# Two cross-attention layers on eight cores: first tile and Wq loaded by chunks, 13 identity matmuls in place of 50, all calls in a new order

## The edit

- x of the first tile comes in four DMAs of 256 KB in place of two of 512 KB, and so does Wq. Each chunk has its own semaphore; the host lays the arrays out to fit.
- The DMAs are issued in another order.
- The queries of the first tile are taken chunk by chunk over four banks.
- `warm_up` is called for 13 identity matmuls in two places, in place of 50 in nine places.
- The lists of calls of all five engines and the table `RINGS` are ordered anew. No formula of a call is changed.

```diff
-            def load_x(t, half):
-                rows = slice((2 * t + half) * P, (2 * t + half + 1) * P)
-                sp.dma_start(XF[:, t, half * C // 2:(half + 1) * C // 2, :],
-                             xt[rows, :].rearrange("p (c n) -> p c n", n=T)).then_inc(x_in[t][half], 16)
+            def load_x0(c):
+                sp.dma_start(XF[:, 0, c, :], x0t[c * P:(c + 1) * P, :]).then_inc(x_in[0][c], 16)
+
+            def load_x1(half):
+                sp.dma_start(XF[:, 1, half * C // 2:(half + 1) * C // 2, :],
+                             x1t[half * P:(half + 1) * P, :].rearrange("p (c n) -> p c n", n=T)).then_inc(x_in[1][half], 16)
+
+            def load_wq(c):
+                sp.dma_start(stage["wq"][:, c, :], wq[c * P:(c + 1) * P, :]).then_inc(weight_in["wq"][c], 16)
...
SyncE:
+            load_x0(1)
+            load_x0(0)
             load_vectors()
+            for n in range(2):
+                load_wq(n)
+            load_masks()
             load_context()
-            load_masks()
-            load_x(0, 0)
-            load_weight("wq", 0)
-            load_x(0, 1)
             for n in range(2):
                 load_weight("wk", n)
-            load_weight("wq", 1)
+            for n in range(2, 4):
+                load_x0(n)
+            load_wq(2)
             load_weight("wv", 0)
+            load_wq(3)
+            load_small("small_q")
+            load_small("small_o")
+            load_weight("wv", 1)
             load_small("small_k")
-            load_weight("wv", 1)
-            load_x(1, 1)
-            load_small("small_o")
+            load_x1(0)
+            spread_blocks0()
+            load_x1(1)
             load_small("small_v")
+            spread_keys0(0)
             load_weight("wo", 1)
-            load_x(1, 0)
-            spread_blocks0()
-            load_weight("w1", 0)
-            load_weight("wo", 0)
-            load_small("small_q")
-            for n in range(2):
+            for n in range(1, 3):
                 spread_keys0(n)
-            load_weight("w2", 0)
-            load_weight("w1", 1)
-            spread_keys0(2)
             for n in range(3):
                 stack0(0, n)
+            load_weight("w1", 1)
             stack_max0(0)
...
VectorE:
+            scale_gains()
+            x_lo(0, 0)
+            weight_lo("wq", 0)
+            x_lo(0, 1)
             count_keys()
-            x_lo(0, 0)
-            scale_gains()
-            mask_columns()
-            x_lo(0, 1)
-            for n in range(2):
-                weight_lo("wq", n)
+            weight_lo("wq", 1)
             mean_context()
             for n in range(4):
                 weight_lo("wk", n)
...
TensorE:
-            warm_up(22)
+            warm_up(12)
+            query(0, 0, 0)
+            for n in range(2, 4):
+                query(0, n, 0)
+            query(0, 1, 0)
             context_sums()
-            for n in range(2):
-                query(0, 0, n)
-            warm_up(4)
-            query(0, 3, 0)
-            for n in range(2):
-                query(0, 2, n)
+            query(0, 0, 1)
+            query(0, 2, 1)
+            query(0, 1, 1)
             context_spread()
+            query(0, 3, 1)
             for n in range(4):
                 keys_of(n)
+            warm_up(1)
...
-            warm_up(5)
-            max_unit(1, 11)
+            for n in range(7, 9):
+                max_unit(1, n)
+            query(1, 3, 1)
+            for n in range(9, 11):
+                max_unit(1, n)
             scores(0, 0, 0)
-            for n in range(12, 14):
+            for n in range(11, 14):
                 max_unit(1, n)
-            warm_up(4)
+            scores(0, 0, 1)
+            query(1, 3, 2)
             for n in range(14, 17):
                 max_unit(1, n)
-            for n in range(1, 4):
+            for n in range(2, 4):
                 scores(0, 0, n)
-            for n in range(17, 19):
-                max_unit(1, n)
-            warm_up(3)
-            for n in range(19, 22):
+            max_unit(1, 17)
+            query(1, 3, 3)
+            for n in range(18, 22):
                 max_unit(1, n)
```

More of the change, by code:

```diff
@@ L278, in build @@
         lo_done = {n: sem(f"{n}_lo") for n in WEIGHTS + SMALLS}
-        x_in = [[sem(f"x{t}_half{half}_in") for half in range(2)] for t in range(NT)]
+        x_in = [[sem(f"x0_chunk{c}_in") for c in range(C)], [sem(f"x1_half{half}_in") for half in range(2)]]
         small_in = {n: sem(f"{n}_in") for n in SMALLS}
-        weight_in = {n: [sem(f"{n}_half{half}_in") for half in range(2)] for n in WEIGHTS}
+        weight_in = {n: [sem(f"{n}_part{k}_in") for k in range(C if n == "wq" else 2)] for n in WEIGHTS}
         gains_ready, small_q_ready = sem("gains_ready"), sem("small_q_ready")
@@ L577, in _ @@
                 q_lo(0, n)
-            for n in range(3):
+            for n in range(2):
                 x_lo(1, n)
@@ L884, in _ @@
             o_evac(1, 3)
-            exps1(0, 0, 4)
-            for n in range(4):
+            for n in range(5):
                 exps1(0, 0, n)
@@ L889, in _ @@
                 exps1(0, 1, n)
-            o_hi(1, 1)
+            weight_hi("w2", 2)
             exps1(0, 1, 4)
-            for n in range(2, 4):
+            for n in range(1, 4):
                 o_hi(1, n)
             o1_hi(0)
+            weight_hi("w2", 3)
             y_sq(1, 0)
@@ L897, in _ @@
                 y_hi(1, n)
-            for n in range(1, 3):
+            for n in range(1, 4):
                 y_sq(1, n)
[L900 to L906, removed]
+            for n in range(2, 4):
+                y_hi(1, n)
+            for n in range(4):
                 x_split(0, n)
@@ L909, in _ @@
             q1_hi(1)
-            for n in range(3):
+            for n in range(2):
                 hidden(0, n)
             neg_max1(1)
-            hidden(0, 3)
+            for n in range(2, 4):
+                hidden(0, n)
+            exps1(1, 0, 4)
             for n in range(4):
                 exps1(1, 0, n)
-            for n in range(4):
+            for n in range(5):
                 exps1(1, 1, n)
-            for n in range(2):
-                exps1(1, n, 4)
             o1_hi(1)
@@ L1178, in _ @@
                 weight_lo("wk", n)
[L1179 to L1193 removed]
+            for n in range(2, 4):
+                x_lo(0, n)
@@ L1194, in _ @@
+            context_scales()
+            for n in range(2):
+                keys_scaled(n)
+            weight_lo("wq", 2)
+            for n in range(2, 4):
+                keys_scaled(n)
+            fill_masked()
+            mean_x(0)
+            weight_lo("wq", 3)
+            weight_lo("wv", 0)
+            keys_lo()
+            for n in range(1, 3):
+                weight_lo("wv", n)
+            q_scaled(0, 0)
+            weight_lo("wv", 3)
+            for n in range(1, 4):
                 q_scaled(0, n)
-            for n in range(12):
+            for n in range(11):
@@ L1196, in _ @@
                 maxima(0, n)
-            small_lo("small_v")
-            for n in range(12, 16):
-                maxima(0, n)
+            mask_columns()
             value_rows_rest()
-            for n in range(16, 27):
+            for n in range(11, 26):
                 maxima(0, n)
             mean_x(1)
-            small_lo("small_q")
-            maxima(0, 27)
-            value_rows1()
-            for n in range(28, 32):
-                maxima(0, n)
-            small_lo("small_o")
@@ L1210, in _ @@
-            q_scaled(1, 0)
-            weight_lo("wo", 0)
-            for n in range(1, 3):
-                q_scaled(1, n)
-            for n in range(2):
+            maxima(0, 26)
+            small_lo("small_o")
+            small_lo("small_v")
+            for n in range(27, 32):
+                maxima(0, n)
+            for n in range(2):
+                q_scaled(1, n)
+            small_lo("small_k")
+            for n in range(3):
+                maxima(1, n)
+            small_lo("small_q")
@@ L1215, in _ @@
+            for n in range(3, 7):
                 maxima(1, n)
-            small_lo("small_k")
-            for n in range(2, 11):
+            q_scaled(1, 2)
+            for n in range(7, 18):
                 maxima(1, n)
             q_scaled(1, 3)
-            for n in range(11, 24):
+            for n in range(18, 30):
                 maxima(1, n)
             max_rows()
-            for n in range(24, 27):
-                maxima(1, n)
             for n in range(2):
-                weight_lo("w1", n)
@@ L1227, in _ @@
-            for n in range(27, 29):
-                maxima(1, n)
-            for n in range(1, 3):
                 weight_lo("wo", n)
-            for n in range(29, 31):
-                maxima(1, n)
+            maxima(1, 30)
             for n in range(2, 4):
-                weight_lo("w1", n)
-            key1_lo()
-            maxima(1, 31)
-            weight_lo("wo", 3)
```

(188 more changed lines are left out.)

368 lines of the change are left out of this document (180 added, 188 removed).

## The program it belongs to

```python
# layer 0: 16 heads of 32
q_norm, c_norm = rmsnorm(query, g_q), rmsnorm(context, g_c)
Q, K, V = q_norm @ Wq, c_norm @ Wk, c_norm @ Wv        # split into heads
attn = softmax(where(context_mask, Q @ K.T * scale, -inf))
x = rmsnorm(query + (attn @ V) @ Wo, g_out)
# layer 1: 8 heads of 16, keys and values from the same context
attn = softmax((x @ W_q) @ (ctx @ W_k).T * scale)
X = x + (attn @ (ctx @ W_v)) @ W_o
h = relu(X @ w1.T + b1)
return h @ w2.T + b2 + X
```

## Baseline

| | before |
|---|---|
| median of 3 runs (lowest to highest) | 203.12 us (201.69 to 206.4) |
| the profiled execution, time | 203.5 us |
| its span on the slowest core (core 7) | 201.8 us |
| spans of the eight cores | 197.5 to 201.8 us |
| TensorE busy, matmul | 187.1 us (93%) |
| VectorE busy | 149.2 us (74%) |
| ScalarE busy | 103.2 us (51%) |
| GpSimd busy | 60.5 us (30%) |
| chain that ended last: TensorE / SyncE's queue / VectorE / DMA | 56% / 18% / 9% / 6% |
| identity matmuls of `warm_up` (100 passes), busy | 16.1 us |

### Profiler output for the unedited kernel

How to read it: one execution, slowest core, us unless ns; L and a number is a source line. 1 busy time by engine, 2 the same in 40 slices (tenths; PEclk the granted TensorE clock), 3 DMA queues, 4 the chain that set the end, 5 groups by cost and what they waited for, 6 DMA issues and landing times.

```text
span 201.8 us, 3435 instructions; the slowest of 8 cores (197.5 to 201.8 us)
## 1 busy us (share of the span) xinstructions
PE 187.1 (93%) x1282; PEld 93.9 (47%) x1282; DVE 149.2 (74%) x284; ACT 103.2 (51%) x187; POOL 60.5 (30%) x69
## 2 busy tenths in 40 slices
PE   5969999979969999999799999999979999999993
PEld 5946857637437442444343323344525433434441
DVE  6478999766967999957137989899999736584422
ACT  2577167861147574645683869277343590324500
POOL 4334207876041300440720011615760000072000
PEclk9997999999999999999999999999999999999999
DMA  4999917769700000481401100000001000021122
GB/s 79 289 322 308 339 58 135 197 187 234 139 3 0 3 0 0 108 205 36 129 12 33 46 5 0 3 2 0 0 20 52 11 0 0 0 93 69 51 104 104
DMA packets 12245, 17.04 MB, mean 84 GB/s; under 512 B 4116, under 2 KB 8516, under 8 KB 12228
## 3 DMA queue, kind: packets, MB, share of 16 engines
q1 hardware_dynamic: 12228, 16.81, 29.8%
HBM read 9.78 MB, written 2.10 MB: 59 GB/s over the span
## 4 chain that ended last, share of the span: by engine, by line
PE 56%; SPq 18%; DVE 9%; DMA 6%; issue 4%; ACT 3%; POOL 2%; ACTq 0%; DVEq 0%; POOLq 0%
PE bank L1334 28%; SPq L405 8%; SPq L380 4%; PE bank L1482 3%; PE bank L1471 3%; DMA XF<-xt 3%; PE bank L1508 3%; PE bank L1356 2%; PE bank L1490 2%; PE bank L1551 2%; PE bank L1448 2%; PE bank L1589 2%; PE bank L1568 2%; DMA Qst<-Qs 2%; DVE W L944 2%
## 5 line engine op out<-in xcount | busy, mean ns | idle before, releaser
L1063 DVE TENSOR_REDUCE mx<-bank 128x2 f32<-128x308 f32 x64 | 26.5, 469 | 7.0 <-PE bank L1448 6.8
L1334 PE MATMUL bank<-AT,WQ 128*128 128x512 f16 x108 | 26.5, 388 | 1.7 <-DVE WQ L944 1.7
L1334 PE MATMUL bank<-HS,W 128*128 128x512 f16 x96 | 21.7, 379 | 0.0
L1334 PE MATMUL bank<-AO,WO 128*128 128x512 f16 x96 | 21.4, 379 | 0.0
L545 POOL TENSOR_TENSOR AO<-Ou,AO 128x512 f16<-128x512 f32 x8 | 9.6, 1214 | 39.2 <-ACT AO L717 39.2
L553 POOL TENSOR_TENSOR XF<-XF,vectors 128x512 f32<-128x512 f32 x8 | 10.5, 1334 | 28.8 <-DVE AT L1155 28.8
L690 ACT ACTIVATE Pr<-bank 128x512 f32<-128x512 f32 x32 | 16.9, 621 | 4.3 <-PE bank L1471 4.3
L1356 PE MATMUL bank<-ident 128*128 128x128 f32 x100 | 16.1, 323 | 2.5 <-POOL quad L507 2.5
L1356 PEld LDWEIGHTS bank<-ident 128*128 128x128 f32 x100 | 15.4, 236 | 3.3 <-POOL quad L507 2.5
L1334 PEld LDWEIGHTS bank<-AT,WQ 128*128 128x128 f16 x108 | 10.5, 102 | 12.9 <-DVE AT L1052 2.1
L1448 PE MATMUL bank<-Kblk,Qs 128*128 128x308 f16 x64 | 12.7, 295 | 3.4 <-ACT V L630 1.5
(11 more groups left out here) (178 smaller groups left out, 347.7 us busy)
## 6 DMA issues: line engine op xcount, KB each, us to landing
Qst<-Qs SPq DMA_DIRECT2D x24, 128.0 KB, 3.4
XF<-xt SPq DMA_DIRECT2D x4, 512.0 KB, 11.4
out<-outb SPq DMA_DIRECT2D x8, 256.0 KB, 2.0
Ou<-wq SPq DMA_DIRECT2D x2, 512.0 KB, 9.6
Pr<-wk SPq DMA_DIRECT2D x2, 512.0 KB, 10.3
Pr<-wv SPq DMA_DIRECT2D x2, 512.0 KB, 13.2
AO<-wo SPq DMA_DIRECT2D x2, 512.0 KB, 11.3
XS<-w1t SPq DMA_DIRECT2D x2, 512.0 KB, 6.3
```

What stands on the lines that cost most here:

```text
L1063: dve.tensor_reduce(mx[:, s, 4 * m + 2 * half:4 * m + 2 * half + 2], bank("f", f, f"m{n}")[:, 0:UNIT].rearrange("p (h k) -> p h k", h=2), ...
L1334: ins = pe.matmul(dst, lhs(p, c), rhs(q, c), start=c == 0 and n == 0, stop=c == chunks - 1 and n == len(PASSES) - 1)
```

## Measured

The kernel now needs 4.0% less time.

The changed kernel takes 195.12 us (median of 4 runs), the kernel before 202.96 us in the same comparison. The ratio is 0.960, with a 95% interval of 0.952 to 0.968: about 8 us, or 4%, are gone. The profiled execution took 193.92 us; its cores' spans are 187.0 to 192.2 us, and the slowest is core 6 (before: core 7).

What follows compares the result with a forecast made beforehand. Where the change acts first, the kernel was taken as bound by the loads and what is made of them. The terms 2.8 + 1.5 + 0.5 = 4.8 us off 203.1 us gave 198.3 us, range 194.5 to 202.8 us.

Steps and rivals of the forecast that it cites:

- The head: Start of the kernel: first query some 4.5 us sooner, spreading of keys and queries 2.5 to 3 us sooner; 2.8 us counted.
- The first warm-up: Identity matmuls at 2.50 to 10.10 us: they run in idle time, so cutting 44 passes to 24 gives nothing.
- The later fillers: Identity matmuls between 62 and 67 us: 2.87 us on the chain, 1.5 us counted, as VectorE's maxima are close behind.
- The new order later: Later calls reordered, with layer 1's weights moved behind the urgent queue entries: 0.5 us off.
- The way to the other side: First 60 us: TensorE pauses more, clock falls, bank order adds waits; net 4 us lost, about 207.5 us; over 2% slower 0.10.

## Looking back

### Why the prediction was right, and where it was wrong

The forecast was 198.3 us, with 194.5 to 202.8 as range; the measured 195.1 us lies inside, on the way that was forecast, but 3 us below. The sum had three terms, 2.8 us for the earlier head, 1.5 us for the fillers and 0.5 us for the new order later. The first came out, the other two were far too small, and the time lies inside only because the range was 8 us wide.

**Main cause.** The 8 us come from the first 80 us, in three pieces of nearly the same size in the profiled executions. First, the keys can be spread 2.8 us sooner, as the first tile and Wq are loaded ahead of the context and by chunks: with only the first loads in the old order the spread came 4.8 us later in the median (28.80 against 23.99 us), with halves of 512 KB in place of chunks 4.2 us later. Second, from that spread to the first split of the second tile's queries 2.8 us came off (26.2 to 23.4). Third, from there to the last scores of the first tile 3.0 us came off, and here the four combinations were measured, on cores at full clock: old order with fillers (identity matmuls that nobody reads) 25.66 us, old order without them 25.27, new order with them 25.32, new order without them 22.65. So neither does it alone. In the old order TensorE waits for other engines once the fillers are gone (2.2 us on one core), and VectorE is busy for 22.6 us of the 25.27; in the new order VectorE has some 2.4 us less there and real matmuls stand where TensorE would wait, but the fillers take up what that frees. In whole kernels: the old order without its later fillers took 1.003 of the time of before (0.999 to 1.008), the new order with all 50 fillers 0.988 (0.983 to 0.992), and the change as made 0.960 (0.952 to 0.968). About 5.6 of the 8 us thus hang on the absence of 37 fillers in the new order, the ten at the head among them, and the rest is what order and loads give with the fillers in.

**The head: right in its size, with a wrong term.** The first query was to start some 4.5 us sooner and the spreading of the keys 2.5 to 3 us. It was 4.5 us (13.43 to 8.97) and 2.8 us (27.15 to 24.33). The second number was made of 1.5 us for less data ahead of Wk and 1.2 us for two splits of x that VectorE would no longer have ahead of the keys. The lists don't have the 1.2 us: both orders have two splits of x ahead of the context's means, and the new one has two more ahead of the scaling of the keys, with one split of Wq and one of Wv less. So that the sum met 2.8 us is in part luck. Not foreseen was how steep this place is. With the first loads in the old order the first query was only 1.8 us later on the slowest core, but the spread 6.0 us; with halves of 512 KB the medians were 2.0 and 4.2 us. On six of eight cores in each of these runs TensorE fell to the lower of its two levels, 1.2 in place of 2.4 GHz (granted clock 0.50), behind pauses of 2.2 to 4.4 us; the cores that kept it had paused for 1.2 to 2.4 us. With 20 fillers in place of 12 ahead of the late data the clock stayed at 1.00 on all eight cores up to the spread, and the spread came 3.3 us sooner, of which 0.6 us is an earlier first query and the rest the clock. The page "TensorE: Matmul & The Clock Gate" of the Trainium skill says in its Part 1 that the throttled clock is the default state and that activity releases it; the windows agree, with 1.00 behind the longer warm-up and 0.50 behind the pause.

**The first warm-up: wrong.** It was said that cutting its 44 passes to 24 gives nothing. That was read from the old order, in which TensorE still waited after them. In the new one data is there at 8 to 9 us, and with 44 passes the warm-up ran to 9.90 us on the slowest core and held up the first query; the median start moved from 8.30 to 9.62 us and the spread by 0.9 us.

**The later fillers: mis-sized.** 2.87 us of them stood on the chain between 62 and 67 us, and 1.5 us were counted because VectorE's maxima were thought to be close behind. In the old order they are worth nothing, in the new one all of their time: with them back, the stretch between the second tile's first query split and the first tile's last scores takes 25.32 us in place of 22.65, with the same 2.67 us of identity matmuls on the chain. A row on the chain says that an instruction was busy there, not that its removal shortens the chain; behind these fillers stood waits for ScalarE, 2.2 us of them on one core of the old order once they were out.

**The new order later: mis-sized.** It was put at 0.5 us. From the spread of the keys to the second tile's queries 2.8 us came off. With the loads back among the spreads the kernel lost between 0.6 us (cores of the undisturbed die) and 2.3 us (all cores with a clock above 0.95), and with the 50 fillers back 1.2 us returned in this stretch; the rest wasn't isolated. Putting tile 1's last query matmuls in a row, in place of one by one between the maxima, brought back 1.4 us of the 3.0 that came off in the next stretch on cores at full clock, and all of it on the five cores whose clock fell to 0.91 to 0.93. What moving VectorE's splits of w1 out of that stretch gave wasn't tested alone. What could be taken for the main field of the new order, the 120 us behind tile 0's scores, gave 0.8 us.

**The way to the other side: hardly met.** More pauses at the lower clock were feared, worth 4 us beyond all gains, for 207.5 us (203.1 and 4 make 207.1). The changed kernel's slowest core shows 1.00 in every window of 5 to 20 us up to 180 us. Two of its other cores fell for a while, one to 0.73 at 15 to 20 us and one to 0.88 at 50 to 60 us, and ended at 190.4 and 192.1 us, against 192.2. The danger was real, though: it is a part of what the variants with later first loads lost.

### What to carry to other kernels

Before counting a filler or any other removable instruction on the chain as a gain, ask what its engine would wait for in its place; here some 2.7 us of fillers were worth 0.4 us at most in one order and all of their time in another. Where real work can stand in the waits, or the engine that is waited for can be given less to do there, change that first and then drop the filler. At the head of a kernel, match the warm-up to the arrival of the first data: too short, and a late start is paid twice through the lower clock; too long, and the warm-up itself is the wait.

### What the runs showed of the hardware

A delay of the first data was amplified, not absorbed. With the first loads in the old order, 1.8 us at the first query became 6.0 us at the spread of the keys on the slowest core; its first matmuls ran at half clock (12 query matmuls 4.39 us against 2.75), and cores that kept the full clock needed 15.24 us from the first query to the spread, where it needed 19.6. Cores of one program differ here: with halves two cores kept the full clock and six did not, with first queries between 9.2 and 10.8 us.

SyncE's issuing isn't small in this kernel. In the kernel after, one stack of queries is 12 DMAs, and the queue takes 8.71 us to issue them, while one lands 2.5 us (median) after its issue. Start us, us, engine line, core 6:

```profile
24.33 2.68 SPq L374 DMA_DIRECT2D Kblk<-KT  x4
...
31.76 6.36 SPq L384 DMA_DIRECT2D Kst<-KT  x8
38.22 8.71 SPq L409 DMA_DIRECT2D Qst<-Qs  x12
```

The page "DMA: Bandwidth & Descriptors" of the Trainium skill, under "Issuing engines are not separate DMA queues", says that issuing from several engines saves only the sequencer's time, which is usually small relative to the DMA itself. Here it is not: at 0.7 us for each of many small DMAs SyncE was issuing for 22.3 of the 24.7 us between the first spread and the split of the second tile's queries. Whether a second issuing engine would shorten it wasn't tried.
